# Residual as two fp32r products, two unit products fewer in the closing, LoRA blocks split, x loaded first

## Chip, cores and metric

One Trainium2 chip, 8 cores. Each core computes one batch element of 512 tokens by 256 features; nothing is exchanged. The metric is the device time of the slowest core in microseconds.

## What is computed

Two gated cross-attention blocks with a feed-forward block each, cut to the outer lines and the first attention:

```python
# _L0_xattn_ref: 16 heads of 16 features, softmax over 512 keys, biases, Wo
scores = einsum('bnlh,bnph->bnlp', qm, km) / sqrt(16)
out = einsum('bnlp,bnph->bnlh', softmax(scores), vm) ... @ Wo.T + bo
# _L0_ffn_ref: rmsnorm, self-attention, residual; rmsnorm, 8 SwiGLU experts, top 2
# _L1_ffn_ref: 8 LoRA experts of rank 64, exact gelu, top 2 softmax gates
x = x + tanh(g_xattn[0]) * _L0_xattn_ref(_layernorm(x), ctx, ctx, mask, ...)
x = x + tanh(g_ffn[0])   * _L0_ffn_ref(_layernorm(x), ...)
x = x + tanh(g_xattn[1]) * _L1_xattn_ref(_layernorm(x), ctx, ctx, ...)
x = x + tanh(g_ffn[1])   * _L1_ffn_ref(_layernorm(x), ...)
```

## The kernel before

One program per core, written engine by engine with semaphores: TensorE (PE), VectorE (DVE), ScalarE (ACT), GpSimd (POOL) and SyncE (SP), whose queue issues most DMAs. Stages run in order: attention layers 0, 1, the expert stage ("swiglu"), attention layer 2, and the LoRA stage. Projections and scores use fp32r products on data split into a high part (rounded to fp32r) and a low part (the rest), three products for one; other matrix products are plain fp32, which the trace records as two PE instructions each.

An attention layer (`attention`, line 749 on PE) runs 46 steps. In step i < 32 PE makes the scores of a pair of heads whose maxima DVE reduces (line 1365). POOL splits the maxima of a finished pair (`split_max`, 570). In steps 8 to 39 `score_again` (836) makes the transposed scores, ACT takes their exponentials (1150), and two steps later `weigh` (892) multiplies them with the values. From step 35 the closing is woven in, by `during`: O g (transposes of a group's weighed values, 709), OT c (transposes of the normalised output, 715), `add_residual` at steps 37 and 40 (873), which opens the accumulation of two token tiles by unit matrix times residual in fp32, `add_first_chunk` at steps 42 and 43 (884), and Y (719), the second chunk of the output projection. O 3 waits for ACT's `copy_out` (1100) of the last group, OT 1 for DVE's normalisation of O 3. The residual is `x_res` in layers 0 and 2, with the output bias added by POOL in `bias_residual` (554), and `h_res` in layer 1, written by POOL (595, semaphore `kept`).

`keep_clock` (865) issues fp32 products of the unit matrix with itself whose results nobody reads. Such unit products stand where PE would otherwise wait; in the closing two each go in front of O 3, OT 1 and Y 0 (line 775).

In the LoRA stage (`lora`, 971) PE transposes the normalised x (T), makes the gate logits (L), transposes them (LT), and `experts_in(q)` makes block q of the expert inputs, six products of 512 columns. DVE finds the top two from LT, and GT transposes the gates; the spread products (1005) need DVE's copy of GT and stand behind the last `experts_in`.

At the start SP issues constants (98.5 KB, the unit matrix among them), x (512 KB), context (512 KB), mask and three weights (464 to 469). On PE seven unit products wait for the constants, then C transposes the context, two unit products, T transposes the normalised x, one unit product, and K projects. ACT copies C's results and rounds the weights behind that; POOL makes their low parts after the norm (532).

Of the kernel before, what the change touches and what calls it, by code (L numbers as in the profile page):

```python
# [11 lines left out]
F32 = mybir.dt.float32  # L12
# [195 lines left out]
def build(nc, ins, out_d):  # L208
# [18 lines left out]
    def sb(name, shape, dt=F32):  # L227
        return stack.enter_context(nc.sbuf_tensor(name, shape, dt))
# [4 lines left out]
    def sems(names):  # L233
        return [sem(n) for n in names.split()]
# [4 lines left out]
    def const(name, rows=slice(0, P)):  # L239
# [48 lines left out]
    one_rows = sb("one_rows", [P, P], F32R)  # L288
    pair_pick = const("pair_pick")
    exp_early = sb("exp_early", [P, 1])  # L290


    flat = lambda t: t.rearrange("p a b -> p (a b)")
# [36 lines left out]

    const_loaded, ctx_loaded, x_loaded, mask_loaded, lora_loaded = sems(
        "const_loaded ctx_loaded x_loaded mask_loaded lora_loaded")
    bias_loaded = sems("first_bias_loaded second_bias_loaded")
    wo_loaded = sems("first_wo_loaded other_wo_loaded")
    w_loaded = {k: sem(f"w_loaded_{k}") for k in KINDS_W}
# [57 lines left out]
    def tiles_of(dram):  # L393
        return dram.rearrange("(p t) d -> p t d", p=P)
# [40 lines left out]
    def _(sp):  # L435
# [20 lines left out]
        def load_expert(e):  # L456
# [4 lines left out]
                sp.wait_ge(pv_done, 2 * SCORE_STEPS)  # L461
            sp.dma_start(raw[e % 3], ins["exp_w"][e]).then_inc(raw_loaded[e % 3], 16)

        sp.dma_start(consts[:, 0:CONST_FIRST], ins["consts"][:, 0:CONST_FIRST]).then_inc(const_loaded, 16)
        sp.dma_start(x_res[:, :, :], tiles_of(ins["x"])).then_inc(x_loaded, 16)
        sp.dma_start(c_in[:, :, :], tiles_of(ins["ctx"])).then_inc(ctx_loaded, 16)
        sp.dma_start(mask_b[:, :], ins["mask"]).then_inc(mask_loaded, 16)
        for kind in KINDS_W:
# [51 lines left out]
    def _(pool):  # L520
# [40 lines left out]
        def split_weight(layer, m):  # L561
# [5 lines left out]
            pool.wait_ge(w_high, 3 * layer + m + 1)  # L567
            low_weight(m)

        def split_max(layer, i):  # L570

            n = PAIRS * layer + i
            pool.wait_ge(maxed, UNITS * layer + SIDES * NT * (i + 1))
            if n >= 2:
                pool.wait_ge(x_made, x_index[((n - 2) // PAIRS, "N", (n - 2) % PAIRS)] + 1)
            pool.tensor_copy(max_parts[:, n % 2, :, 0, :], neg_max[:, n % 2]).then_inc(max_high, 1)  # L576
            pool.wait_ge(max_high, n + 1)
            pool.tensor_tensor(max_parts[:, n % 2, :, 1, :], neg_max[:, n % 2], max_parts[:, n % 2, :, 0, :].bitcast(F32),
                               ALU.subtract).then_inc(max_split, 1)

        pool.wait_ge(gate_made, 1)
        for i in range(PAIRS):
            split_max(0, i)
            if i == 1:
                gate_bias(0)
            if i == 6:
                gate_wo(0)
            if i in (2, 3, 4):
                split_weight(1, i - 2)
            if i == 5:  # L590
                bias_residual(0, 0)
# [5 lines left out]
        for i in range(PAIRS):  # L597
            split_max(1, i)
            if i == 0:
                gate_bias(1)  # L600
            if i == 1:
                gate_wo(2)
            if i in (2, 3, 4):
                split_weight(2, i - 2)

        def low_weights(e):
            for n, i in splits_during(e):
# [25 lines left out]
        for i in range(PAIRS):  # L633
            split_max(2, i)
            if i == 0:
                bias_residual(1, 3)
            if i in (2, 3):
                split_lora(i - 2)
        for q in range(NQ // 2):
            pool.wait_ge(l_hid_made, q + 1)  # L640
            pool.tensor_tensor(l_hid_part[1][:, q, :], l_hid_g[:, q, :], l_hid_part[0][:, q, :].bitcast(F32),
                               ALU.subtract).then_inc(l_low_pool, 1)
# [5 lines left out]
    def _(pe):  # L648
# [100 lines left out]
        def attention(layer):  # L749
# [7 lines left out]
            for i in range(STEPS):  # L757
# [14 lines left out]
                        if PV_AT[pair][kt] == i:  # L772
                            weigh(layer, pair, kt)
                for kind, k, _ in during[layer].get(i, ()):
                    if (kind, k) in (("O", NG - 1), ("OT", NC - 1)) or (kind, k) == ("Y", 0):
                        keep_clock(WARM_CLOSING, WARM_CLOSING_BANK)
                    if kind not in ("N", "K", "Q"):
                        task(layer, kind, k)
# [94 lines left out]
        def add_residual(layer, pair):  # L873

            if pair == 0:
                pe.wait_ge(maxed, UNITS * (layer + 1))
                if CROSS[layer]:
                    pe.wait_ge(res_biased, layer // 2 + 1)
                else:
                    pe.wait_ge(kept, NT)  # L880
            pe.matmul(ps[:, x_bank[x_index[layer, "Y", pair]], :], ident, (x_res if CROSS[layer] else h_res)[:, 2 * pair:2 * pair + 2, :],  # L881
                      start=True, stop=False)

        def add_first_chunk(layer, t):

# [85 lines left out]
        def lora():  # L971
            LOW_ORDER = (0, 2, 1, 3)

            def experts_in(q):
                k = 0
                for c in range(NC):
                    for wp, ap in PASSES:
                        last = pe.matmul(ps_h[:, q, :], l1_part[wp][:, c, q * P:q * P + P], x_part[ap][:, c, :],
                                         start=k == 0, stop=k == 5)
                        k += 1  # L980
                last.then_inc(h_made, 1)

            def experts_out(q):

# [7 lines left out]
            keep_clock(WARM_PARTS)  # L992
            task("lora", "L", 0)
            pe.wait_ge(l_low, 2)
            experts_in(0)
            task("lora", "LT", 0)
            experts_in(1)
            experts_in(2)
            task("lora", "GT", 0)
            experts_in(3)  # L1000
            pe.wait_ge(x_dve, x_dve_of(("lora", "GT", 0)))
            pe.wait_ge(spread_set, 1)
            for q in range(NQ):
# [555 lines left out]
```

## Time and profile before

| | us |
|---|---|
| times of the runs | 420.51, 421.57, 430.37; median 421.57 |
| profiled execution | 420.92 |
| its span, slowest core (core 6) | 419.0 |
| spans of the 8 cores | 416.5 to 419.0 |
| busy, slowest core: PE, DVE, ACT, POOL | 404.6, 287.2, 204.6, 126.0 |

The rows of the trace stand in groups further down. In a row of the timeline the first two numbers are the start and the length in us, xN the number of instructions merged, and the bracket the idle time of the engine before it with what ended it. L with a number is a line of the kernel before.

### The profile page before, as it was taken

Reading aid. Unit: us, or ns where it says so; the run is one execution under the profiler, and the core shown is the slowest. Engines: PE = TensorE matmul, PEld = TensorE weight load, DVE = VectorE, ACT = ScalarE, POOL = GpSimd, SP = SyncE. Lnnn points to the kernel's source line nnn. Section 1 sums busy time; section 2 is a strip of 40 time slices with the busy share of each in tenths; the row PEclk is TensorE's granted clock in tenths of the full one; section 3 lists DMA queues with packets and bytes.
Section 4 is the critical chain, followed back from the end, with each engine's and each line's share of the span. In section 5 each row is a group of like instructions: output and inputs, shape, how many; then the busy total and the mean of one; then the engine's idle time right before and its main releaser. Section 6 shows DMA issues by size and latency. Waiting matters only on the chain.

```text
span 419.0 us, 7287 instructions; the slowest of 8 cores (416.5 to 419.0 us)
## 1 busy us (share of the span) xinstructions
PE 404.6 (97%) x2734; PEld 274.4 (65%) x2734; DVE 287.2 (69%) x548; ACT 204.6 (49%) x383; POOL 126.0 (30%) x146
## 2 busy tenths in 40 slices
PE   5999999999899999999999999999999999999997
PEld 5655333486544335778888888888898553334966
DVE  4777995256869942568877777777766889962546
ACT  3425888523268886646242333332111348885142
POOL 2502342004323102454554463645220216000002
PEclk9999999999979999999999999999999999999999
DMA  6384400403520000930041230300222400000001
GB/s 191 84 199 115 129 3 4 155 3 111 179 65 29 3 2 10 316 128 3 0 152 62 90 150 1 151 2 0 102 66 91 152 3 3 3 4 0 2 2 50
DMA packets 10918, 29.47 MB, mean 70 GB/s; under 512 B 1764, under 2 KB 2660, under 8 KB 9860
## 3 DMA queue, kind: packets, MB, share of 16 engines
q1 hardware_dynamic: 9496, 25.31, 18.7%
q10 hardware_dynamic: 1388, 3.70, 3.0%
q8 instruction: 22, 0.36, 0.4%
q14 instruction: 12, 0.10, 0.1%
HBM read 18.52 MB, written 0.52 MB: 45 GB/s over the span
## 4 chain that ended last, share of the span: by engine, by line
PE 90%; DVE 4%; issue 1%; ACT 1%; DMA 1%; ACTq 0%; SPq 0%; DVEq 0%
PE ps L931 21%; PE ps L911 13%; PE ps L948 11%; PE ps L862 8%; PE ps L833 8%; PE ps L868 5%; PE ps L817 4%; PE ps L682 4%; PE ps L694 2%; DVE neg_max L1365 2%; PE ps L666 2%; PE ps L714 2%; PE ps L881 2%; PE ps L725 1%; DMA h_res<-in_ctx 1%
## 5 line engine op out<-in xcount | busy, mean ns | idle before, releaser
L1365 DVE TENSOR_REDUCE neg_max<-ps 128x1 f32<-128x512 f32 x192 | 123.0, 686 | 22.7 <-PE ps L833 13.7
L1150 ACT ACTIVATE probs<-ps 128x512 f32<-128x512 f32 x192 | 104.1, 599 | 31.0 <-PE ps L862 30.2
L911 PE MATMUL ps<-probs,v_aug 128*32 128x256 f32 x768 | 61.7, 393 | 0.0
L1184 ACT ACTIVATE o_t<-ps 128x512 f32<-128x512 f32 x32 | 19.1, 598 | 81.3 <-PE ps L931 81.3
L931 PE MATMUL ps<-x_part,stacks 128*128 128x512 f32 x192 | 46.6, 392 | 0.0
L931 PE MATMUL ps<-x_part,odd_space 128*128 128x512 f32 x192 | 46.5, 391 | 0.0
L862 PE MATMUL ps<-stacks 50*128 50x512 f32 (+1 forms) x192 | 44.9, 461 | 1.3 <-ACT probs L1150 1.3
L576 POOL CAST max_parts<-neg_max 128x8 fp32r<-128x8 f32 x24 | 4.5, 190 | 126.6 <-DVE neg_max L1365 126.6
L931 PEld LDWEIGHTS ps<-x_part,stacks 128*128 128x128 f32 x192 | 35.0, 188 | 7.2 <-ACT x_part L1049 0.2
L868 PE MATMUL ps<-consts 128*128 128x128 f32 x242 | 36.5, 292 | 3.2 <-DMA consts<-in_consts 3.2
L931 PEld LDWEIGHTS ps<-x_part,odd_space 128*128 128x128 f32 x192 | 35.1, 188 | 6.7
L868 PEld LDWEIGHTS ps<-consts 128*128 128x128 f32 x242 | 32.9, 203 | 7.4 <-issue 3.2
L833 PE MATMUL ps<-stacks 48*128 48x512 f32 (+1 forms) x144 | 36.3, 500 | 1.4 <-DVE neg_max L1365 1.1
L833 PEld LDWEIGHTS ps<-stacks 48*128 48x128 f32 (+1 forms) x144 | 13.8, 186 | 30.9 <-DVE neg_max L1365 26.7
L911 PEld LDWEIGHTS ps<-probs,v_aug 128*32 128x32 f32 x768 | 15.1, 108 | 25.9 <-issue 14.7
L862 PEld LDWEIGHTS ps<-stacks 50*128 50x128 f32 (+1 forms) x192 | 18.6, 186 | 16.1 <-ACT probs L1150 6.1
L948 PEld LDWEIGHTS ps<-stacks,qk_part 128*128 128x128 f32 x192 | 25.1, 191 | 1.6 <-POOL qk_part L621 0.4
L948 PE MATMUL ps<-stacks,qk_part 128*128 128x256 f32 x192 | 25.6, 283 | 0.0
L948 PE MATMUL ps<-odd_space,odd_hid 128*128 128x256 f32 x128 | 25.1, 282 | 0.0
L817 PE MATMUL ps<-qk_part,odd_space 64*128 64x512 f32 x144 | 22.9, 424 | 1.4 <-DVE neg_max L1365 0.8
L948 PEld LDWEIGHTS ps<-odd_space,odd_hid 128*128 128x128 f32 x128 | 20.8, 191 | 0.5
L1434 DVE TENSOR_TENSOR o_raw<-o_t,ps 128x512 f32<-128x512 f32 x16 | 11.0, 687 | 14.0 <-PE ps L931 14.0
(172 smaller groups left out, 583.6 us busy)
## 6 DMA issues: line engine op xcount, KB each, us to landing
stacks<-qk_part SPq DMA_DIRECT2D x68, 128.0 KB, 3.0
probs<-in_exp_w SPq DMA_DIRECT2D x5, 1536.0 KB, 8.0
raw<-in_exp_w SPq DMA_DIRECT2D x2, 1536.0 KB, 8.8
w_raw<-in_att_w ACTq DMA_DIRECT2D x6, 256.0 KB, 2.7
raw<-in_exp_w ACTq DMA_DIRECT2D x1, 1536.0 KB, 6.4
raw<-in_lora_w SPq DMA_DIRECT2D x2, 512.0 KB, 4.9
w_raw<-in_att_w SPq DMA_DIRECT2D x3, 256.0 KB, 6.9
wo<-in_att_w SPq DMA_DIRECT2D x3, 256.0 KB, 3.5
```

Of the source, the lines that this page charges most:

```text
L682: last = pe.matmul(out, w_part[wp][:, m, c, tile(i)], data[ap][:, c, :], start=(n, c) == (0, 0), stop=(n, c) == (K_PIECES - 1, NC - 1))
L817: last = pe.matmul(banks[side], q_alone[at, pair, qp, t * P:t * P + P], qk_part[at, 1, kp, 0, :], start=n == 0 and not MASKED_LAYER[layer] ...
L833: pe.matmul(ps[:, M_BANK[SIDES * i + side], :], q_stack[at, pair, t * P:t * P + P], k_stack[at, pair, :], start=True, stop=True).then_inc( ...
L862: pe.matmul(ps[:, E_BANK[SIDES * i + side], :], k_stack[at, pair, kt * P:kt * P + P], q_stack[at, pair, :], start=True, stop=True).then_in ...
L868: pe.matmul(ps[:, bank, 0:P], ident, ident, start=True, stop=True)
L911: last = pe.matmul(ps[at:at + VW, PV_BANKS[pair // 2], cols], v_aug[:, kt, SIDES * pair + side, :], probs[:, (NT * pair + kt) % PROBS, sid ...
L931: last = pe.matmul(dst[:, f % 2, :], part(e, wp, which)[:, c * FF + f * P:c * FF + f * P + P], x_part[ap][:, c, :], start=k == 0, stop=k == 5)
L948: last = pe.matmul(ps_y[:, t % 2, 0:D], hid_part[e % 2][ap][:, f, t * P:t * P + P], part(e, wp, 2)[:, f * D:f * D + D], start=k == 0, stop ...
L1150: act.activation(probs[:, slot, side, :], ps[:, E_BANK[SIDES * e + side], :], ACT.Exp, scale=SCALE).then_inc(exped, 1)
L1184: act.activation(silu[:, f % 2, :], ps_g[:, f % 2, :], ACT.Silu).then_inc(silu_made, 1)
L1365: dve.tensor_reduce(neg_max[:, pair % 2, side, t:t + 1], ps[:, M_BANK[SIDES * i + side], :], AX.X, ALU.max, negate=True).then_inc(maxed, 1)
L1434: dve.tensor_tensor(hid[f % 2][:, :], silu[:, f % 2, :], ps_u[:, f % 2, :], ALU.mult)
```

## The change

The residual product becomes two fp32r products with a unit matrix in fp32r: POOL makes that matrix and the residual's high and low part in space that the experts use at another time (`split_residual`), in layer 0 behind the maxima of pair 6, in layers 1 and 2 behind those of pair 5; `gate_wo(0)` moves behind pair 7. PE waits for `res_split` in place of `res_biased` or `kept`. The unit products in front of O 3 and OT 1 go, those of Y 0 stay. In the LoRA stage the last two products of block 0 move behind LT, and the first two of block 3 in front of GT; within a block the products are ordered by part first. SP issues x in front of the constants.

```diff
--- before.py
+++ after.py
@@ -288,6 +288,8 @@
     one_rows = sb("one_rows", [P, P], F32R)
     pair_pick = const("pair_pick")
     exp_early = sb("exp_early", [P, 1])
+    res_part = [odd_space[:, 1, i * NT * D:(i + 1) * NT * D].rearrange("p (t d) -> p t d", t=NT) for i in range(2)]
+    ident_fast = odd_space[:, 1, 2 * NT * D:2 * NT * D + P]
 
 
     flat = lambda t: t.rearrange("p a b -> p (a b)")
@@ -330,6 +332,7 @@
 
     const_loaded, ctx_loaded, x_loaded, mask_loaded, lora_loaded = sems(
         "const_loaded ctx_loaded x_loaded mask_loaded lora_loaded")
+    res_high, res_split = sems("residual_high residual_split")
     bias_loaded = sems("first_bias_loaded second_bias_loaded")
     wo_loaded = sems("first_wo_loaded other_wo_loaded")
     w_loaded = {k: sem(f"w_loaded_{k}") for k in KINDS_W}
@@ -461,8 +464,8 @@
                 sp.wait_ge(pv_done, 2 * SCORE_STEPS)
             sp.dma_start(raw[e % 3], ins["exp_w"][e]).then_inc(raw_loaded[e % 3], 16)
 
+        sp.dma_start(x_res[:, :, :], tiles_of(ins["x"])).then_inc(x_loaded, 16)
         sp.dma_start(consts[:, 0:CONST_FIRST], ins["consts"][:, 0:CONST_FIRST]).then_inc(const_loaded, 16)
-        sp.dma_start(x_res[:, :, :], tiles_of(ins["x"])).then_inc(x_loaded, 16)
         sp.dma_start(c_in[:, :, :], tiles_of(ins["ctx"])).then_inc(ctx_loaded, 16)
         sp.dma_start(mask_b[:, :], ins["mask"]).then_inc(mask_loaded, 16)
         for kind in KINDS_W:
@@ -567,6 +570,14 @@
             pool.wait_ge(w_high, 3 * layer + m + 1)
             low_weight(m)
 
+        def split_residual(layer):
+
+            source = x_res if CROSS[layer] else h_res
+            pool.tensor_copy(ident_fast, ident).then_inc(res_high, 1)
+            pool.tensor_copy(res_part[0], source[:, :, :]).then_inc(res_high, 1)
+            pool.wait_ge(res_high, 2 * layer + 2)
+            pool.tensor_tensor(res_part[1], source[:, :, :], res_part[0].bitcast(F32), ALU.subtract).then_inc(res_split, 1)
+
         def split_max(layer, i):
 
             n = PAIRS * layer + i
@@ -584,6 +595,9 @@
             if i == 1:
                 gate_bias(0)
             if i == 6:
+                pool.wait_ge(res_biased, 1)
+                split_residual(0)
+            if i == 7:
                 gate_wo(0)
             if i in (2, 3, 4):
                 split_weight(1, i - 2)
@@ -602,6 +616,9 @@
                 gate_wo(2)
             if i in (2, 3, 4):
                 split_weight(2, i - 2)
+            if i == 5:
+                pool.wait_ge(kept, NT)
+                split_residual(1)
 
         def low_weights(e):
             for n, i in splits_during(e):
@@ -636,6 +653,9 @@
                 bias_residual(1, 3)
             if i in (2, 3):
                 split_lora(i - 2)
+            if i == 5:
+                pool.wait_ge(res_biased, 2)
+                split_residual(2)
         for q in range(NQ // 2):
             pool.wait_ge(l_hid_made, q + 1)
             pool.tensor_tensor(l_hid_part[1][:, q, :], l_hid_g[:, q, :], l_hid_part[0][:, q, :].bitcast(F32),
@@ -772,7 +792,7 @@
                         if PV_AT[pair][kt] == i:
                             weigh(layer, pair, kt)
                 for kind, k, _ in during[layer].get(i, ()):
-                    if (kind, k) in (("O", NG - 1), ("OT", NC - 1)) or (kind, k) == ("Y", 0):
+                    if (kind, k) == ("Y", 0):
                         keep_clock(WARM_CLOSING, WARM_CLOSING_BANK)
                     if kind not in ("N", "K", "Q"):
                         task(layer, kind, k)
@@ -874,12 +894,10 @@
 
             if pair == 0:
                 pe.wait_ge(maxed, UNITS * (layer + 1))
-                if CROSS[layer]:
-                    pe.wait_ge(res_biased, layer // 2 + 1)
-                else:
-                    pe.wait_ge(kept, NT)
-            pe.matmul(ps[:, x_bank[x_index[layer, "Y", pair]], :], ident, (x_res if CROSS[layer] else h_res)[:, 2 * pair:2 * pair + 2, :],
-                      start=True, stop=False)
+                pe.wait_ge(res_split, layer + 1)
+            for part in range(2):
+                pe.matmul(ps[:, x_bank[x_index[layer, "Y", pair]], :], ident_fast, res_part[part][:, 2 * pair:2 * pair + 2, :],
+                          start=part == 0, stop=False)
 
         def add_first_chunk(layer, t):
 
@@ -971,14 +989,14 @@
         def lora():
             LOW_ORDER = (0, 2, 1, 3)
 
-            def experts_in(q):
-                k = 0
-                for c in range(NC):
-                    for wp, ap in PASSES:
+            def experts_in(q, products=(0, 1, 2)):
+                for n in products:
+                    wp, ap = PASSES[n]
+                    for c in range(NC):
                         last = pe.matmul(ps_h[:, q, :], l1_part[wp][:, c, q * P:q * P + P], x_part[ap][:, c, :],
-                                         start=k == 0, stop=k == 5)
-                        k += 1
-                last.then_inc(h_made, 1)
+                                         start=(n, c) == (0, 0), stop=(n, c) == (2, NC - 1))
+                if products[-1] == 2:
+                    last.then_inc(h_made, 1)
 
             def experts_out(q):
 
@@ -992,12 +1010,14 @@
             keep_clock(WARM_PARTS)
             task("lora", "L", 0)
             pe.wait_ge(l_low, 2)
-            experts_in(0)
+            experts_in(0, (0, 1))
             task("lora", "LT", 0)
+            experts_in(0, (2,))
             experts_in(1)
             experts_in(2)
+            experts_in(3, (0,))
             task("lora", "GT", 0)
-            experts_in(3)
+            experts_in(3, (1, 2))
             pe.wait_ge(x_dve, x_dve_of(("lora", "GT", 0)))
             pe.wait_ge(spread_set, 1)
             for q in range(NQ):
```

## Rows read from the trace of the kernel before

**Rows 1.** The page, part 4: the chain that ended last, shares of the span by engine.
```profile
PE 90%; DVE 4%; issue 1%; ACT 1%; DMA 1%; ACTq 0%; SPq 0%; DVEq 0%
```

**Rows 2.** Cores: span, mean granted TensorE clock.
```profile
core 5: 416.5 us, clock 1.000
core 6: 419.0 us, clock 0.991
core 7: 417.5 us, clock 1.000
```

**Rows 3.** Windows, core 6, layer 1's start: stretch, length, busy time by engine, granted clock, DMA.
```profile
110.00:114.00 4.00, 3.12 (x20) 1.96 (x18) 3.35 (x7) 0.39 (x1) 0.59 (x3) 1.00 0.57 187
114.00:118.00 4.00, 4.00 (x16) 2.58 (x15) 1.97 (x4) 1.91 (x5) 1.35 (x1) 0.54 0.50 166
```

**Rows 4.** Chain in order of time: start, us, what; an expert projection, a residual.
```profile
274.32 2.75 PE ps L931 x12
...
380.44 1.06 PE ps L881 x2
```

**Rows 5.** Timeline, closing of layer 2: start, us, engine, line, operation, idle before.
```profile
382.02 1.08 ACT L1150 ACTIVATE probs<-ps 128x512 f32<-128x512 f32 x2 [0.97 <-PE ps L862]
...
386.80 1.13 PE L890 MATMUL ps<-wo,o_t 128*128 128x256 f32 x4
386.93 0.60 ACT L1104 ACTIVATE w_raw<-ps 128x512 f32<-128x512 f32 x1 [2.24 <-PE ps L911]
...
387.76 0.61 PE L868 MATMUL ps<-consts 128*128 128x128 f32 x4
...
388.21 0.60 PE L714 MATMUL ps<-consts,w_raw 128*128 128x128 f32 x4
...
389.14 0.42 DVE L1298 TENSOR_TENSOR x_norm<-ps,rec 128x256 f32<-128x256 f32 x1
...
389.95 0.60 PE L718 MATMUL ps<-consts,x_norm 128*128 128x128 f32 x4
```

**Rows 6.** Timeline of POOL in layer 2.
```profile
345.59 1.04 POOL L629 CAST w_part<-raw 128x1024 fp32r<-128x1024 f32 x1
346.71 2.38 POOL L631 TENSOR_TENSOR w_part<-raw,w_part 128x1024 fp32r<-128x1024 f32 x1
...
367.60 0.19 POOL L576 CAST max_parts<-neg_max 128x8 fp32r<-128x8 f32 x1 [5.09 <-DVE neg_max L1365]
```

**Rows 7.** Timeline of the LoRA stage.
```profile
401.85 1.05 PE L741 MATMUL ps<-consts,x_norm 16*128 16x8 f32 x8
...
402.83 3.01 PE L978 MATMUL ps<-x_part,w_part 128*128 128x512 f32 x12
...
406.24 0.60 PE L746 MATMUL ps<-consts,gate_split 128*16 128x128 f32 x4 [0.40 <-DVE gate_split L1459]
...
406.87 0.68 DVE L1311 CAST gates_t<-ps 16x512 fp32r<-16x512 f32 x1 [0.78 <-PE ps L746]
...
408.14 1.19 PE L1005 MATMUL ps<-gates_t,gate_spread 16*128 16x512 f32 x4
```

**Rows 8.** Timeline of the start, core 6.
```profile
3.21 3.35 PE L868 MATMUL ps<-consts 128*128 128x128 f32 x14 [3.21 <-DMA consts<-in_consts]
5.55 1.41 DVE L1223 BATCH_NORM_STATS2 stats<-x_res 128x6 f32<-128x256 f32 x4 [5.55 <-DMA x_res<-in_x]
...
7.60 1.94 PE L661 MATMUL ps<-consts,h_res 128*128 128x128 f32 x8 [1.04 <-DMA h_res<-in_ctx]
...
10.87 3.78 POOL L524 TENSOR_TENSOR w_part<-w_raw,w_part 128x512 fp32r<-128x512 f32 x3 [7.49 <-ACT w_part L1119]
...
12.07 1.64 PE L682 MATMUL ps<-c_part,w_part 128*128 128x512 f32 x6
```

**Rows 9.** Timeline of PE at the start, first core 5, then core 7.
```profile
11.76 1.86 PE L682 MATMUL ps<-c_part,w_part 128*128 128x512 f32 x6
...
13.13 1.80 PE L682 MATMUL ps<-c_part,w_part 128*128 128x512 f32 x6
```

## Prediction

> **What bounds the kernel now.** I read first the chain that ended last, then the cores, then the timeline at each place where the diff puts its hand. By the chain, TensorE (PE) sets 90% of the span [rows 1], so an edit counts where it takes a piece out of PE's chain or makes PE wait; work on GpSimd (POOL) counts only through what waits for it. The metric is the slowest core. That was core 6, 1.5 us behind the next one shown [rows 2], and the windows of its layer 1 say why: from 114 to 118 us the granted clock was 0.54, after a stretch in which PE was busy for 3.12 us of 4 [rows 3]. That is an accident of this core, not something the diff touches. Cores 5 and 7 show something else: core 7 began its key projection 1.37 us after core 5 (13.13 against 11.76) [rows 9], and its span is 1.0 us longer [rows 2]. What is lost in front of the first projection is not made good later, so the start counts almost in full.
>
> The profiled execution took 420.92 us with a span of 419.0, so 1.9 us lie around the span. The median shown, 421.57, is 0.65 higher than that execution; the lowest is 420.51. I make the sum against 420.92.
>
> **Residual by two fp32r products.** Each layer has two residual products, for pair 0 and pair 1. Each is one fp32 product, recorded as two PE instructions, and takes 1.06 us on the chain [rows 4]. The fp32r product of the same 128 rows and 512 columns takes 2.75 / 12 = 0.229 us in the expert projections [rows 4]; two of them are 0.46. Saving 0.60 each, six times: 3.6 us. No row has an fp32r product in just this place. The dearest near row is the first key projection, six products in 1.64 us, or 0.27 each [rows 8]: then 1.06 - 0.55 = 0.51, six times 3.1. I take 3.6, as the expert row has the same shape in a full stream; the bounds are 3.1 and 3.6.
>
> Does the saving reach the end? Around the first residual the other engine that could bind is ScalarE with its exponentials. Behind the residual it waited 0.97 us for PE's next scores [rows 5]; with the residual 0.60 shorter, 0.37 of that wait is left. So PE still comes last there, and both savings reach the last weighing product, behind which `copy_out` and the closing hang.
>
> **What the split costs.** `split_residual` puts three POOL instructions ahead of the split of a later pair's maxima: a cast of the unit matrix, a cast of 128x1024 and a subtraction of 128x1024. The two large ones exist in the trace with the same shape in `split_lora`: 1.04 and 2.38 us [rows 6]. The cast of 128x128 lies between the 0.19 of the smallest cast [rows 6] and the 1.04 of the large one; I take 0.3. Sum 3.7 us, some 4 with gaps. The POOL row of layer 2 behind which the block lies idle for 5.09 us [rows 6] shows the hole: POOL waits that long for the next pair's maxima. The block fits with 1 us over, so it costs nothing; without that cover each us too much would delay the next maxima, their DMA and the scores that wait for it. In layers 0 and 2 `bias_residual`, which the new wait names, stands earlier in the same POOL program and is done; layer 1 waits for `kept`, equally POOL's own. PE's new wait for `res_split` is at step 37, two pairs after the split, and everything of PE stands behind it; it is met long before. `gate_wo(0)` moves one pair later; its reader is the first output chunk at step 42, after all maxima, so that hides too.
>
> **No unit products before O 3 and OT 1.** In the closing of layer 2 the first chunks start at 386.80, two unit products (four instructions) at 387.76, and the transposes of O 3 at 388.21 [rows 5]: the unit products hold them for 0.45. What else O 3 waits for is ScalarE's copy, which ends at 386.93 + 0.60 = 387.53 [rows 5]. Without the unit products O 3 starts at 387.76, 0.45 earlier. OT 1 starts at 389.95; its data leave VectorE at 389.14 + 0.42 = 389.56 [rows 5]. Those move with O 3 to 389.11, and with 0.1 for the handover OT 1 starts at 389.2. PE's other work would let it go at 387.76 plus the 389.95 - 388.21 = 1.74 that lay between, less the second 0.45: 389.05. So VectorE comes last, and OT 1 gains 0.75. I take 0.73 with a little for the handover, times three layers: 2.2 us. Bounds: only the first pair of unit products is gained, 3 x 0.45 = 1.35; both in full, 2.7.
>
> **LoRA blocks in two pieces.** LT starts at 401.85, after six products of the first block; with four it starts 2 x 0.229 = 0.46 earlier, and the chain of the top two on VectorE, which ended in PE's 0.40 us wait in front of GT at 406.24 [rows 7], ends at about 405.78. But PE now has sixteen products between LT and GT, not twelve: LT's successors started at 402.83 [rows 7], now 402.37, and 16 x 0.229 = 3.66 makes 406.03. So PE is late there instead of VectorE, and GT gains only 0.2. Behind GT stand four products, not six: the 1.90 us from GT to the spread products at 408.14 [rows 7] becomes 1.44, from 406.05 to 407.49. The copy of GT's result ends at 406.87 - 0.2 + 0.68 = 407.35 [rows 7], just in time. Gain 0.65; bounds 0.3 and 0.9.
>
> **x ahead of the constants.** SP's queue issues x, constants, context, mask, weights. In front of the context lie the same bytes, so it lands as before; the constants now land about when x did, at 5.55 on core 6 instead of 3.21 [rows 8]. Norm 0 may start up to half a us earlier, but the first seven unit products also wait for the constants, and they stand in front of C on PE. They take 3.35 us [rows 8] and used to be hidden behind the context's transfer. Now they end at 5.55 + 3.35 = 8.90, and C starts there, not at 7.60: 1.30 later. POOL's low weights are behind ScalarE's work on C (wait ended by ScalarE [rows 8]), so they follow. If all that comes after keeps its length, the projection is 1.30 late. Against that stands the clock: the unit products of the start take 0.239 us an instruction, those of the closing 0.45 / 4 = 0.11 [rows 5, 8], so the start ran at the lower of the two levels, 1.2 GHz, though the column of the granted clock has 1.00. PE is now busy without a break from 5.55 on; before, it fell idle for 1.04 us in front of C [rows 8]. If it has reached the higher level when C starts, C takes 0.97, and POOL, which began 10.87 - 9.54 = 1.33 after C's end, begins at 11.20, 0.3 later than before. So the loss is between about 0.3 and 1.3; x earlier can give back up to 0.4 on a core where T waits for the norm, so the lower bound is -0.1. I take the middle, 0.7.
>
> **Sum.** 3.6 + 2.2 + 0.65 - 0.7 = 5.75 us. 420.92 - 5.75 = 415.2 us. All good bounds: 3.6 + 2.7 + 0.9 + 0.1 = 7.3, 413.6; all bad: 3.1 + 1.35 + 0.3 - 1.3 = 3.45, 417.5.
>
> **Rivals.**
> First, the drop of core 6 does not recur on any core. For it: nothing in the diff touches layer 1's start. Against it: the times shown, 420.51 and 421.57, give no hint of an execution without it. The slowest is then a core like core 7, 1.5 lower [rows 2]: 413.7.
> Second, the residual saving is swallowed, because ScalarE or the copies behind the last weighing set the end of the heads. For it: the slack left behind the first residual is only 0.37. Against it: the same row, PE still last. Then 415.2 + 3.6 = 418.8.
> Third, slower: with the unit products gone from the closing, PE drops to 1.2 GHz there. Place: from O 3 to the norm of the next stage, three times. Price: on core 6 the four us from 114 lost (1 - 0.54) x 4 = 1.84 us of full-rate work [rows 3]; with as much again in the next four, an estimate, 3.7; three of them 11.0, so 415.2 + 11.0 = 426.2. It cancels the gain from 5.75 / 3 = 1.9 us a closing. Against it: the fall came after PE had been idle 0.88 us of 4, and in the new closing I count some 0.15 us in front of OT 1 and 0.3 in front of Y.
> The Trainium skill, in "TensorE: Matmul & The Clock Gate", Part 4 on the transposes, says that transposes do not count as busy for the clock as other matmuls do; by that rule the closing, rich in transposes, would lose its clock and the third rival would hold. This trace speaks against it: on core 6 the clock rose within the stretch from 7.60 to 12.07, of which C's transposes alone took 1.94 and T's followed [rows 8].
>
> **Chances.** The forecast 0.65; the first rival 0.15; the second 0.12; the third 0.04; the rest, 0.04, is more gain than any bound. A measurement here tells about 2% from no change: under 413.1 is faster. Of the first rival and the rest about 0.11 lies there; slower is the third rival, 0.04; within 2% 0.85. The range takes the bounds, 413.6 to 417.5, widened by the scatter of the times shown (-0.4, +0.65) and by a part of the second rival: 413.0 to 418.6.
>
> **What would show it.** In the closing: two residual products at 0.23 each, O 3 0.45 and OT 1 a further 0.3 earlier against the last weighing. In LoRA: no PE wait in front of GT, the spread products 0.65 sooner after L. At the start: the unit products at 5.5 to 7 us and C at their end, later than before. POOL: three new instructions of under 4 us in the hole before the maxima. I am wrong if C starts where it did, if ScalarE's wait behind the residual is gone, or if a closing shows a granted clock below 1.

## The result and the profile after

The changed kernel takes 415.93 us (median of 10 runs, 414.95 to 442.89) against 421.98 us for the kernel before (10 runs): a ratio of 0.9869, with a 95% interval of 0.9851 to 0.9888. The ratio leaves disturbed executions out, in which single cores ran for a while at a lower clock and which reach 440 us. 415.2 us was forecast, in a range of 413.0 to 418.6.

The profiled execution took 415.83 us. Its page gives the span, and the chain that ended last by engine; the view of cores gives the spans (two of the eight here).

```profile
span 413.9 us, 7248 instructions; the slowest of 8 cores (411.9 to 413.9 us)
...
PE 89%; DVE 5%; ACT 2%; issue 2%; DMA 1%; POOL 0%; SPq 0%; DVEq 0%; POOLq 0%; ACTq 0%
```

```profile
core 3: 413.9 us, clock 1.000
...
core 7: 411.9 us, clock 1.000
```

TensorE (PE) still sets the span [rows 1]. What is gone is the core that was late by its clock: core 6 had 0.991 and 419.0 us [rows 2]. Core 3 is now the slowest by a late start.

The eight cores start at different times, so I cut each span at marks of PE's timeline and compare the pieces, which agree between cores within 0.06 us (K3 and the rest apart). K3 is the start of the second pair of key products; "rest" is the span from there to the end (its ends vary by some 0.3 from core to core, so means stand for it).

| piece | before | after | gain |
| --- | --- | --- | --- |
| K3, mean of 8 cores (latest) | 13.07 (13.74) | 13.03 (14.29) | 0.0 (-0.55) |
| last score for the maxima to first output chunk, each layer | 15.40 | 14.62 | 0.78 x 3 = 2.34 |
| first chunk to Y, each layer | 4.32 | 3.66 | 0.66 x 3 = 1.98 |
| Y of layer 1 to the first expert product | 7.98 | 8.61 | -0.63 |
| gate logits to spread products | 8.80 | 8.23 | 0.57 |
| rest, mean of the seven cores at a clock of 0.999 or more | 403.95 | 399.75 | 4.2 |

The four pieces add up to 2.34 + 1.98 - 0.63 + 0.57 = 4.26, so the 4.2 of the rest is accounted for. The profiled executions differ by more, 419.0 - 413.9 = 5.1: core 6 had a rest of 406.35, 2.40 above the others for its fall of the clock, and began early (K3 at 12.62); core 3 began at 14.29, 1.67 later. That makes 4.2 + 2.4 - 1.67 = 4.9.

The closing of layer 2 in the timeline of core 3 (start, us, engine, line, operation, idle before), which answers to [rows 5]; PEld is TensorE's loading of weights, which runs beside its products:

```profile
377.27 0.30 PEld L899 LDWEIGHTS ps<-odd_space 128*128 128x128 f32 x2 [0.41 <-issue]
377.27 0.73 PE L899 MATMUL ps<-odd_space 128*128 128x512 f32 x2
377.94 0.19 PEld L882 LDWEIGHTS ps<-stacks 50*128 50x128 f32 x2 [0.37 <-issue]
377.94 0.50 PE L882 MATMUL ps<-stacks 50*128 50x512 f32 x2
378.54 1.09 ACT L1170 ACTIVATE probs<-ps 128x512 f32<-128x512 f32 x2 [0.58 <-PE ps L882]
...
382.92 1.13 PE L908 MATMUL ps<-wo,o_t 128*128 128x256 f32 x4
383.05 0.60 ACT L1124 ACTIVATE w_raw<-ps 128x512 f32<-128x512 f32 x1 [1.84 <-PE ps L929]
383.88 0.60 PE L734 MATMUL ps<-consts,w_raw 128*128 128x128 f32 x4
384.81 0.42 DVE L1318 TENSOR_TENSOR x_norm<-ps,rec 128x256 f32<-128x256 f32 x1
385.38 0.63 PE L738 MATMUL ps<-consts,x_norm 128*128 128x128 f32 x4
```

L899 is the new residual: from its start to the next scores 0.67 us, where it was 1.06 [rows 4]. O 3 (L734) begins 0.96 behind the first chunk (L908), where it was 388.21 - 386.80 = 1.41 [rows 5]. OT 1 (L738) follows VectorE (DVE), whose work ends at 385.23.

POOL in layer 2, which answers to [rows 6]:

```profile
359.35 0.29 POOL L576 CAST odd_space<-consts 128x128 fp32r<-128x128 f32 x1
359.58 1.04 POOL L577 CAST odd_space<-x_res 128x1024 fp32r<-128x1024 f32 x1
360.71 2.38 POOL L579 TENSOR_TENSOR odd_space<-x_res,odd_space 128x1024 fp32r<-128x1024 f32 x1
...
364.48 0.19 POOL L587 CAST max_parts<-neg_max 128x8 fp32r<-128x8 f32 x1 [1.39 <-DVE neg_max L1385]
```

The three instructions of the split fill the old hole of 5.09 us down to 1.39; POOL still waits for the maxima, so the split costs nothing.

The LoRA stage, which answers to [rows 7]:

```profile
394.80 1.19 PE L755 MATMUL ps<-x_part,gate_w_part 128*16 128x512 f32 x4 [0.20 <-DVE x_part L1292]
...
396.85 1.03 PE L761 MATMUL ps<-consts,x_norm 16*128 16x8 f32 x8
397.81 3.92 PE L996 MATMUL ps<-x_part,w_part 128*128 128x512 f32 x16
401.57 0.60 PE L766 MATMUL ps<-consts,gate_split 128*16 128x128 f32 x4
...
403.03 1.19 PE L1025 MATMUL ps<-gates_t,gate_spread 16*128 16x512 f32 x4
```

GT (L766) follows the sixteen products without the wait of 0.40 us on VectorE that it had.

Of the loss of 0.63 us behind Y of layer 1 nothing stands in the prediction. Here are VectorE's square of the means and POOL's subtractions for the first expert, first before (core 6), then after (core 3):

```profile
166.12 6.24 POOL L610 TENSOR_TENSOR stacks<-raw,stacks 128x512 fp32r<-128x512 f32 x5 [1.43 <-ACT stacks L1089]
...
172.20 0.18 DVE L1232 TENSOR_TENSOR small<-mean_var 128x4 f32<-128x4 f32 x1
```

```profile
162.97 6.22 POOL L627 TENSOR_TENSOR stacks<-raw,stacks 128x512 fp32r<-128x512 f32 x5 [1.02 <-ACT stacks L1109]
...
168.39 0.82 DVE L1252 TENSOR_TENSOR small<-mean_var 128x4 f32<-128x4 f32 x1
```

The same 128x4 instruction takes 0.82 instead of 0.18, and both times it ends 0.02 us after POOL's last subtraction (172.38 and 172.36; 169.21 and 169.19). The norm behind it, and with it the first expert product, waits. POOL starts 1.33 us behind the first chunk in both kernels, but the closing is 0.66 shorter, so the norm now meets POOL 0.66 earlier in its work.

### The profile page after: what moved, and what is told of

It is laid out like the page before. It is cut to its first block, busy times and chain, and to the rows that moved or that the text cites. A ratio compares the mean times of both kernels' runs of the same rounds, so it can differ in the third digit from the quotient of the medians.

```text
span 413.9 us, 7248 instructions; the slowest of 8 cores (411.9 to 413.9 us)
## 1 busy us (share of the span) xinstructions
PE 396.0 (96%) x2710; PEld 268.3 (65%) x2710; DVE 287.9 (70%) x548; ACT 204.5 (49%) x383; POOL 136.8 (33%) x155
## 4 chain that ended last, share of the span: by engine, by line
PE 89%; DVE 5%; ACT 2%; issue 2%; DMA 1%; POOL 0%; SPq 0%; DVEq 0%; POOLq 0%; ACTq 0%
PE ps L949 21%; PE ps L929 13%; PE ps L966 11%; PE ps L882 8%; PE ps L853 8%; PE ps L888 5%; PE ps L837 4%; PE ps L702 4%; DVE neg_max L1385 2%; PE ps L734 2%; PE ps L745 1%; PE ps L908 1%; PE ps L996 1%; PE ps L714 1%; DMA consts<-in_consts 1%
## 5 line engine op out<-in xcount | busy, mean ns | idle before, releaser
L888 PE MATMUL ps<-consts 128*128 128x128 f32 x218 | 32.1, 290 | 6.7 <-DMA consts<-in_consts 6.7
L888 PEld LDWEIGHTS ps<-consts 128*128 128x128 f32 x218 | 28.6, 201 | 10.5 <-DMA consts<-in_consts 6.7
```

The costliest lines, as they stand in the source:

```text
L888: pe.matmul(ps[:, bank, 0:P], ident, ident, start=True, stop=True)
```

## The experiments

My theory was a sum of independent pieces, with a price for the residual that depends on what stands beside it, and a collision of VectorE with POOL behind layer 1. The rivals: that the loads' order costs 0.5 us, that the residual product is slow by itself, and that the 0.63 comes from the shorter closing in some other way.

**The loads in their old order.** Constants ahead of x, all else as changed.

```diff
-        sp.dma_start(x_res[:, :, :], tiles_of(ins["x"])).then_inc(x_loaded, 16)
         (constants)
+        sp.dma_start(x_res[:, :, :], tiles_of(ins["x"])).then_inc(x_loaded, 16)
```

> The changed kernel with only the order of the first two loads undone: constants first, then x. Theory: x first costs the slowest core about half a us, because the seven unit products in front of the context's transposes wait for the constants, which landed at 4.6 to 6.7 us on the eight cores instead of 2.8 to 3.6; here the transposes of the context start at the context's landing again (7.3 to 9.2), the second pair of key products at 12.4 to 13.7 instead of 12.2 to 14.3, and the time falls by 0.5 us, to about 415.4. Rival: the unit products behind x keep TensorE busy without a gap into the transposes, so that it is at the higher clock sooner, and x first is worth having: then the mean start does not move (13.0 in both traces) and the time is the same or up to 0.5 higher.

Measured: K3 at 13.14 in the mean of the cores and 14.63 at the latest, against 13.03 and 14.29 with x first; the mean rest 399.76, as after. So no loss by x first shows at the start, where I had expected half a us. A small one couldn't show: in the seven profiled kernels that start as the changed one does (the changed kernel itself and six of these experiments), the mean K3 lies between 12.83 and 13.21 and the latest between 13.58 and 14.29. The median, 418.58 us (ratio 0.9975, 0.9932 to 1.0019), is nevertheless 2.7 above the changed kernel's. By the runs' lists of cores this is not the start: nine of twelve executions had a core at a mean clock of 0.992 or less and took 417.3 to 422.1; the three others took 415.9 to 416.2, the time after. Of the changed kernel's twelve executions nine had no core below 0.998, and three had one at 0.922 or 0.923 and took over 441 us. Why this order should meet more falls of the clock stays open; other experiments have them with x first too.

**POOL held back.** The last two low weights of the first expert wait until the norm of the experts' input is done.

```diff
-        for _ in low_weights(-1):
-            pass
+        for done, _ in enumerate(low_weights(-1)):
+            if done == 2 * NC - 1:
+                pool.wait_ge(normed, 3 * NT)
```

> The changed kernel, with one wait added: GpSimd makes the last two of the six low blocks of the first expert only when the norm in front of the expert stage is done (they are read by the first down projection, long after). Theory: in the changed kernel VectorE's square of the means (128x4, both inputs in SBUF) took 0.82 us instead of 0.18 because it waited for GpSimd's subtraction of 128x512 to end, and this is why the stretch from the output projection of layer 1 to the first expert product grew from 7.98 to 8.61. Here the square takes 0.18 again, the stretch 7.98, and the time falls by 0.6 us. Rival: something else that comes later with the earlier closing (a copy of ScalarE, the early value projections) holds the norm: then the square or another step in front of the transposes stays long, the stretch stays at 8.6 and the time is the same.

Timeline of POOL and VectorE, core 0:

```profile
162.98 3.74 POOL L627 TENSOR_TENSOR stacks<-raw,stacks 128x512 fp32r<-128x512 f32 x3 [1.02 <-ACT stacks L1110]
...
168.40 0.16 DVE L1253 TENSOR_TENSOR small<-mean_var 128x4 f32<-128x4 f32 x1
...
171.59 2.51 POOL L627 TENSOR_TENSOR stacks<-raw,stacks 128x512 fp32r<-128x512 f32 x2 [4.87 <-DVE x_norm L1266]
```

With POOL idle the square takes 0.16 us at the same place in the program. Y to the first expert product is 7.93 or 7.94 on every core, and the mean rest 398.99, 0.76 less: all of the loss is back. Time 415.34 us, ratio 0.9877 (0.9855 to 0.9900). The time itself moves by less than the intervals; the pieces decide.

**The residual beside the transposes.** Both residuals one step earlier, next to the transposes of O. In the changed kernel the first stands between a weighing and scores, the second between two weighings.

```diff
-RESIDUAL_AT = [37, 40]
+RESIDUAL_AT = [36, 39]
```

> The changed kernel with the two residual steps moved one step forward each (37 and 40 to 36 and 39), so that they stand directly behind the transposes O 1 and O 2 instead of directly behind weighing products. Theory: the two fp32r products take 0.33 each instead of 0.23 because of their neighbours: the weighing products use the array in column tiles and the scores in row tiles, and each change of tile shape costs about 0.1 us in which TensorE drains; beside transposes, which use the full array as they do, one change in front and one behind go: 0.2 a pair, 1.2 us in all. Rival: 0.33 is the price of such a product on these operands wherever it stands: then the closings are as long as before, and the time is the same within 0.2.

Timeline of PE and its weight loads, core 0:

```profile
377.70 0.66 PE L734 MATMUL ps<-consts,w_raw 128*128 128x128 f32 x4
378.08 0.30 PEld L899 LDWEIGHTS ps<-odd_space 128*128 128x128 f32 x2
378.11 0.71 PE L899 MATMUL ps<-odd_space 128*128 128x512 f32 x2
378.75 1.07 PE L929 MATMUL ps<-probs,v_aug 128*32 128x256 f32 x16
379.76 1.13 PE L908 MATMUL ps<-wo,o_t 128*128 128x256 f32 x4
```

The transposes with the residual behind them take 378.75 - 377.70 = 1.05; in the changed kernel they took 0.59 and the residual, elsewhere, 0.67. That is 0.2 for each of the two, and nearly all of it stands at the transposes: they take 378.11 - 377.70 = 0.41 up to the residual, which itself still takes 0.64 up to the next product. The residual's weights (378.08) are now loaded while the transposes run; in the changed kernel their load waits 0.41 and starts together with the product. The rest comes from the two weighing steps that now stand together (1.01 where they were 0.57 each). Each layer gains 0.53 (expected 0.4), the mean rest (without core 1) is 398.12, 1.63 less. So the same products cost less beside other neighbours: the product isn't slow by itself. The median, 416.14 us (0.9878, 0.9823 to 0.9933), doesn't show the gain, because six of the ten executions had a core with a fall of the clock (0.991 or less); the four without took 414.1 to 414.9. In the profile it is core 1, in the windows of layer 1's start:

```profile
108.00:112.00 4.00, 3.13 (x21) 1.88 (x20) 3.49 (x6) 0.47 (x2) 0.73 (x1) 1.00 0.78 160
112.00:116.00 4.00, 4.00 (x19) 2.74 (x17) 2.25 (x5) 1.74 (x4) 1.93 (x3) 0.64 0.58 176
116.00:120.00 4.00, 4.00 (x20) 2.05 (x18) 1.52 (x3) 2.15 (x5) 0.00 (x0) 0.51 0.01 2
```

It is the picture of [rows 3], on another core of another kernel at the same place.

**The unit products back.**

```diff
-                    if (kind, k) == ("Y", 0):
+                    if (kind, k) in (("O", NG - 1), ("OT", NC - 1)) or (kind, k) == ("Y", 0):
```

> The changed kernel with the unit products in front of O 3 and OT 1 put back. Theory: they held the closing by 0.66 us from the first output chunk to Y (4.32 then, 3.66 without), so the three closings cost 2.0 us more and the time is about 417.9; in layer 1 some 0.6 of it comes back, since VectorE's square then no longer meets GpSimd's subtraction: 417.3. Rival: without them the clock suffers somewhere in the closing and part of the gain is lost; then putting them back costs less than 1 us.

First chunk to Y 4.32 again, Y to the first expert product 7.97, mean rest 401.03, 1.28 more: 1.98 lost and 0.63 regained make 1.35. Time 417.24 us, ratio 0.9915 (0.9884 to 0.9947). In POOL's and VectorE's timeline the square again comes just before POOL's end, at 169.89:

```profile
163.64 6.25 POOL L627 TENSOR_TENSOR stacks<-raw,stacks 128x512 fp32r<-128x512 f32 x5 [1.02 <-ACT stacks L1109]
169.32 0.37 DVE L1248 BATCH_NORM_AGGREGATE mean_var<-stats 128x2 f32<-128x6 f32 x4
169.72 0.19 DVE L1252 TENSOR_TENSOR small<-mean_var 128x4 f32<-128x4 f32 x1
```

**The residual as one fp32 product again.**

```diff
-            for part in range(2):
-                pe.matmul(ps[...], ident_fast, res_part[part][:, 2 * pair:2 * pair + 2, :], start=part == 0, stop=False)
+            pe.matmul(ps[...], ident, (x_res if CROSS[layer] else h_res)[:, 2 * pair:2 * pair + 2, :], start=True, stop=False)
```

> The changed kernel with the residual put in by one fp32 product again; GpSimd still splits it and TensorE still waits for the split. Theory: from the last scores to the first output chunk 15.40 us as in the kernel before, where the changed one has 14.62: 0.39 for each of the two residual steps (1.06 against 0.67), 2.3 us in three layers, and nothing lost through the split or the wait. In layer 1 about 0.6 of it comes back at VectorE's square, as the closing moves away from GpSimd's subtraction. The time is about 417.5. Rival: the split on GpSimd delays the maxima or VectorE; then the stretch is longer than 15.40.

Last score to first chunk 15.39, as before the change, and the mean rest 402.05, 2.30 more: the residual's edit is worth the 2.34 of its piece. The time was 417.40 us. One expectation missed. I thought that the collision would go with the later residual, and it stayed (Y to expert 8.61), for the same reason that the closing causes it: POOL's work hangs on the first chunk and moves with the residual, while the unit products lie between the chunk and the norm.

```profile
163.65 6.23 POOL L627 TENSOR_TENSOR stacks<-raw,stacks 128x512 fp32r<-128x512 f32 x5 [1.43 <-ACT stacks L1108]
168.65 0.37 DVE L1247 BATCH_NORM_AGGREGATE mean_var<-stats 128x2 f32<-128x6 f32 x4
169.05 0.84 DVE L1251 TENSOR_TENSOR small<-mean_var 128x4 f32<-128x4 f32 x1
```

**The LoRA blocks whole.** `experts_in(0)`, LT, `experts_in(1)`, `experts_in(2)`, GT, `experts_in(3)`, as before the change.

```diff
-            experts_in(0, (0, 1))
+            experts_in(0)
...
-            experts_in(0, (2,))
...
-            experts_in(3, (0,))
...
-            experts_in(3, (1, 2))
+            experts_in(3)
```

> The changed kernel with the LoRA blocks whole again (the order of the products within a block stays by part). Theory: from the gate logits to the spread products 8.80 us as in the kernel before, against 8.23: the split is worth 0.57 us. Rival: the order of the products within the block, and not the place of LT and GT, gave the 0.57; then the stretch stays at 8.23.

```profile
397.81 3.01 PE L996 MATMUL ps<-x_part,w_part 128*128 128x512 f32 x12
401.23 0.60 PE L766 MATMUL ps<-consts,gate_split 128*16 128x128 f32 x4 [0.40 <-DVE gate_split L1477]
401.58 1.63 PE L996 MATMUL ps<-x_part,w_part 128*128 128x512 f32 x6
```

PE's wait of 0.40 us in front of GT is back, with twelve products ahead of it and six behind. Logits to spread products 8.80, the mean rest 400.25, 0.50 more. So the place of LT and GT gave the 0.57, not the order of the products within a block, which stayed. The single time, 415.85 us, doesn't show it, as the start varies by as much.

**Four unit products at the start.** x first as changed, but four in place of seven in front of C.

```diff
-WARM_AT_FIRST = {"C": 7, "T": 2, "K": 1}
+WARM_AT_FIRST = {"C": 4, "T": 2, "K": 1}
```

> The changed kernel with four unit products in front of the context's transposes instead of seven. Theory: behind x the constants land late, and on the cores where they land at 6.5 us the transposes of the context wait for the end of the unit products (10.0) and not for the context; with three fewer (1.28 us at the lower clock) they start at 8.7 there. On a core where the clock had risen in time nothing changes. The latest second pair of key products comes at 13.5 or so instead of 14.2, the time falls by 0.5 us. Rival: the unit products are what brings the clock up; with fewer of them the clock rises later by as much, and the second key products come as late as before or later.

C starts at 8.03 in the mean of the cores (8.58 after), K3 at 12.60, at the latest 13.66. The mean is 0.2 below the lowest of the seven kernels named above, but the latest core, which sets the time, lies within their range, so a gain isn't shown. The median is 416.6 us (0.9906, 0.9866 to 0.9946), where 0.5 less than after was expected. Three of the ten executions had a core at 0.98 and took 419.9 to 420.7, one had a core at 0.922 and took 441.6; the six undisturbed ones took 415.2 to 416.9, around 415.4. In the profile core 7 (418.8 us, the others 413.3 or less) fell in the same place as core 1 above, and for longer:

```profile
109.00:113.00 4.00, 3.13 (x20) 1.93 (x19) 3.37 (x6) 0.65 (x2) 1.11 (x3) 1.00 0.65 163
113.00:117.00 4.00, 3.96 (x18) 2.68 (x16) 1.44 (x3) 2.46 (x6) 0.82 (x1) 0.59 0.41 104
...
125.00:129.00 4.00, 4.00 (x24) 1.29 (x24) 2.08 (x4) 2.26 (x5) 0.00 (x0) 0.50 0.02 5
```

**Three edits together.** POOL held, the residual beside the transposes, and four more unit products in layer 1's start, where the falls begin.

```diff
-RESIDUAL_AT = [37, 40]
+RESIDUAL_AT = [36, 39]
-WARM_STEPS = ({}, {1: 1, 2: 1, 5: 1}, ...
+WARM_STEPS = ({}, {1: 1, 2: 1, 4: 1, 5: 1, 7: 3}, ...
-        for _ in low_weights(-1):
-            pass
+        for done, _ in enumerate(low_weights(-1)):
+            if done == 2 * NC - 1:
+                pool.wait_ge(normed, 3 * NT)
```

> The changed kernel with GpSimd's last two blocks held until the norm is done (-0.65 us), the residual steps directly behind the transposes (-1.55 us), and four more unit products in the first eight steps of layer 1, where TensorE waits for VectorE (0.38 and 0.88 us of waits) and where the clock fell on single cores in two profiles. Theory: 415.9 - 2.2 = 413.7 at the median; the fall at layer 1's start no longer shows, so no core lies 2 us and more above the rest with a clock of 0.99 or 0.98. Rival: the added unit products delay the scores they stand in front of, and what the holds give is lost; or the falls have another place and go on.

413.19 us (412.86 to 414.45), ratio 0.9827 (0.9803 to 0.9851); the slowest of its six executions lies below the fastest of the changed kernel (414.95). The mean rest is 397.33, 2.42 less than after, the sum of the two edits (0.76 + 1.63). The windows of layer 1's start on core 1:

```profile
109.00:113.00 4.00, 3.99 (x28) 2.69 (x24) 3.37 (x6) 0.39 (x1) 0.55 (x4) 1.00 0.73 164
113.00:117.00 4.00, 3.82 (x25) 2.54 (x25) 2.13 (x4) 2.76 (x7) 1.52 (x1) 1.00 0.46 139
```

PE is busy for 3.99 us where it had 3.13, and this opening is no longer for it (13.90 us in the changed kernel too from the first scores for the maxima to the first scores for the exponentials). The profiled execution shows no fall, and none of the six took longer than 414.45; that one had six cores at a mean clock of 0.95 without a longer span, and no trace of it was kept. That the filled stretch prevents the falls isn't shown. In the nine profiled kernels with the stretch unfilled PE was busy for 3.12 or 3.13 us of the same 4 (from 10 us behind layer 1's first scores) on all 72 cores, and only three fell: core 6 of the kernel before, core 1 and core 7 above. So eight cores without a fall say little.

## Why the prediction was right, and where it wasn't

The time, 415.93, lies 0.7 above the forecast. But several terms were off, and they partly cancel.

**The residual: the mis-sized term.** The prediction took 0.229 us for an fp32r product from the full stream of the expert projections [rows 4] and saved 0.60 per residual, 3.6 in all, with 3.1 as the worst. Measured: a pair takes 0.67 up to the start of the next product, not 0.46; 0.39 saved, 2.34 in all, outside the bounds. The two prices weren't of one kind: the 1.06 of the old residual was read in its place, the 0.46 in a stream. The bound failed as well, since its dearest row, 0.27 [rows 8], was again a product among its like. The groups of weight loads (PEld) of the changed kernel show what is different (busy, mean ns, idle before):

```profile
L949 PEld LDWEIGHTS ps<-x_part,odd_space 128*128 128x128 f32 x192 | 35.1, 188 | 6.7
...
L899 PEld LDWEIGHTS ps<-odd_space 128*128 128x128 f32 x12 | 1.8, 188 | 2.5 <-issue 2.5
```

A load takes 188 ns in both. In the stream 6.7 / 192 = 0.03 us lie idle before each; before the residual 2.5 / 6 = 0.42 lie idle at each of the six places, and the next scores' load again has 0.37 of issue in front of it. The residual uses the whole 128x128 array; the weighing in front uses it in column strips (128*32), and behind stand scores in rows (50*128) at the first residual, another weighing at the second. The experiment beside the transposes, which use the whole array too, gains 0.53 a layer and confirms that the neighbours set the price. By its rows the price falls due where the division changes: four transposes take 0.41 up to the residual and 0.59 up to scores or a weighing, two weighings together take 1.01 in place of 1.14, and the residual, which still has another division behind it, takes 0.64 in place of 0.67. Three such borders a layer went, for some 0.18 us each (0.53 / 3, an estimate). That it is the change of the array's division, and not some other trait of these neighbours, is argued from the rows. The Trainium skill says the same in "TensorEngine Tiling (Array Packing)", Key Properties: changing the tiling mode drains the TensorE. The rows agree with it, with 0.41 against 0.59.

**The savings reach the end**: right. ScalarE's wait behind the first residual was 0.97 [rows 5] and is 0.58, less by the 0.39 saved; PE still comes last. The second rival, a residual swallowed by ScalarE (418.8), is out.

**The split on POOL**: right in its sizes (0.29, 1.04, 2.38 against 0.3, 1.04, 2.38) and in its cover.

**The closings**: right in the mechanism. O 3 gains exactly 0.45; OT 1 gains 3.15 - 2.46 = 0.69, where 0.75 was worked out, with VectorE last as said. Y gains 0.66, 1.98 in all against 2.2. The transposes and chunks don't lose the clock: in the windows of core 3 from 381 to 390 us the granted clock is 1.00. The third rival (426.2) is out.

**The LoRA blocks**: 0.57 against 0.65. PE, not VectorE, is late at GT, as forecast, but GT gained 0.12 (6.77 behind the logits, not 6.89) where 0.2 was expected: from the first of the sixteen products to GT it took 401.57 - 397.81 = 3.76, not 3.66.

**The start**: forecast 0.7 later, in bounds from 0.1 earlier to 1.3 later; measured 0.0 in the mean of the cores and 0.55 at the latest core. That C waits for the unit products was right: on all eight cores it starts 3.14 or 3.15 behind the first of them (3.35 was reckoned). On core 3 it (L681) follows them with no wait.

```profile
6.65 3.35 PE L888 MATMUL ps<-consts 128*128 128x128 f32 x14 [6.65 <-DMA consts<-in_consts]
...
9.80 1.83 PE L681 MATMUL ps<-consts,h_res 128*128 128x128 f32 x8
...
14.29 0.96 PE L702 MATMUL ps<-c_part,w_part 128*128 128x512 f32 x3 [0.65 <-POOL w_part L527]
```

The step that failed is "C starts there, not at 7.60: 1.30 later", reckoned on core 6 alone. Over the eight cores C started at 8.35 before and at 8.58 now, 0.23 later: core 6 had been one of the earliest, and the constants landed at 5.43 in the mean, a little ahead of the 5.55 that was assumed. C itself took 1.83 on core 3, near the 1.94 of before and not the 0.97 of the good bound. On core 6 C came 0.98 later (8.58) and K3 0.53 later (13.15), near what was forecast. The 0.55 at the latest core is that of one execution each; by the seven kernels above, whose latest K3 lies between 13.58 and 14.29, the 13.74 of the kernel before lies among them, so a loss at the start isn't shown.

**What wasn't foreseen: 0.63 us behind layer 1.** The prediction let all of the closing's gain reach the end and didn't ask what the earlier norm meets on the other engines. It meets POOL. In all ten profiled kernels, on all their cores, the traces fit one rule: the square of the means ends 0.02 us after POOL's last subtraction wherever it runs into it, and takes 0.16 where POOL is held (the two kernels with that edit). The Trainium skill names the mechanism, in "SBUF — State Buffer", Who interferes with whom: a VectorE instruction with two inputs in SBUF contends with a GpSimd instruction that reads SBUF, and the lock is exclusive. The rows agree, up to 0.85 us for 0.16 of work. That POOL's work is the cause is shown, as the delay goes when POOL is held; that the two meet at the access to SBUF no run here shows by itself. VectorE's maxima, which come out of PSUM, show no such delay beside the new split in layer 2.

**The first rival** had its condition come true, but not its time. The fall of core 6 doesn't recur in the undisturbed executions of the changed kernel; yet the time isn't the rival's 413.7, because 2.2 us of the sum were missing. The sum again, with what was measured: 5.75 forecast, less 1.26 (residual), 0.22 (closings), 0.08 (LoRA), 0.63 (collision) and 0.97 (start of the slowest core), plus 2.40 (no fall): 4.99, against 420.92 - 415.83 = 5.09. So that the forecast came close is luck: the terms that fell short, 3.16 in all, and the fall of the clock that stayed away, 2.40, largely cancel. Without falls on either side the change is worth about 4.2 to 4.6: of the executions of the kernel before that stood beside the experiments, seven had no core below 0.999, and they took 419.4 to 420.6, 420.38 in the middle, where the changed kernel's undisturbed ones lie around 415.83.

## What to carry to other kernels

Price a matmul from a row with the same neighbours, not only the same shape: where TensorE alternates between strips and the whole array, a stream's duration is too low. Putting whole-array products next to each other gained 0.53 us a layer here, beside the 0.78 of the cheaper residual. When a stage gets shorter, list what the next stage's small VectorE instructions will run beside; one with two SBUF inputs can stand still for as long as a whole GpSimd instruction lasts. Compare pieces between marks on the same engine, core by core: pieces repeated within 0.06 us here, where the times of whole runs varied by more than the edits were worth.

## What the runs showed of the hardware that was not expected

- Two TensorE products of 128x512 in fp32r took 0.46 us in a stream of their like, and 0.64 to 0.67 up to a product that uses the array in strips. Four transposes of 128x128 took 0.41 us up to a product on the whole array, and 0.59 up to one in strips.
- A VectorE instruction of 128x4 took 0.16 us alone and up to 0.85 beside a GpSimd subtraction of 128x512, whose end it waited for.
- Single cores fall from the higher to the lower level of TensorE's clock (1.2 of 2.4 GHz) at the start of layer 1 and stay there for 7 us (the residual beside the transposes) to some 17 us (four unit products at the start, core 7), which costs up to 7 us of that core's span. In the stretch ahead PE was busy for 3.12 or 3.13 of 4 us in the three cases that a profile caught, but so it was on the 69 other cores of the nine profiled kernels with that stretch, and they kept their clock: the rows don't tell when it happens.
